# Zeros and ones as a second source for VectorE's one-source operations, and a new order of the calls, in a two-layer transformer kernel

## The chip, the cores and the metric

One Trainium2 chip, eight cores. Each core runs the same program on its own eighth of the batch (8 sequences of 64 tokens, 512 tokens of 128 features) and exchanges nothing with the others. The metric is the device time in microseconds of the slowest core. Differences of about 0.3% can be measured. A profiled execution is one run; its span goes from the first to the last instruction of one core.

## What is computed

The reference, cut to what matters, for `x` and `ctx` of shape (64, 64, 128):

```python
x = x + attention(layernorm(x), ctx, Wq, Wk, Wv)              # 16 heads of 8, softmax over 64 keys
x = x + mix(layernorm(x))                                     # r * (relu(k)**2 @ W_v), shifted tokens
x = x + attention(layernorm(x), ctx, Wq, bq, Wk, bk, Wv, bv) @ Wo.T + bo
x = x + experts(layernorm(x))                                 # 8 experts, the 2 best by softmax of the router
# mix:     xr, xk = blends of x and the token before; r = sigmoid(xr @ W_r); k = xk @ W_k
# experts: gate, up = h @ gate_up[e] + bias; act = (clip(up) + 1) * min(gate, 7) * sigmoid(1.702 * gate)
#          out = sum over e of weight[e] * (act @ down[e] + down_bias[e])
```

Everything is float32; the router and the expert matmuls use a split of each number into a float32r high part and a rest.

## The kernel before

A core's 512 tokens are four tiles of 128 tokens (two sequences each). An attention **run** `i` is one tile in one layer: runs 0 to 3 are layer 0, runs 4 to 7 layer 1. There is no loop around the work. Each engine has a hand-written list of calls (from L918 on), which it carries out strictly in this order; every helper waits on semaphores for its inputs and for the buffer that it overwrites. An engine whose next call has to wait does nothing else, so the order of the lists is the schedule.

A run goes: `scores` (TensorE, L491), `find_max` twice, one for each half of the heads (VectorE, L499), in layer 0 `scale_max` (L505: the negative maxima times the layer norm's factor `rstd`, which comes from GpSimd), `shift` twice (L516 in layer 0, L519 in layer 1), `turn_shifted` twice (TensorE transposes, L525), `exponentiate` twice (ScalarE, L533), `mix_values` (TensorE, L549), `normalise` (VectorE, L557, L559). Then, in layer 0, `add_attention` (L565), `measure_mix` (statistics, L187 and L189), `mix_factor`, `mix_offset` (GpSimd, L193 to L199), `apply_mix` (ScalarE, L203), `turn_mix`, `copy_mix`, `project_mix`, `activate_mix`, `square_mix`, `mix_kv` (L647), `finish_mix` (VectorE, L652, L654). Layer 1 starts with statistics, GpSimd's factor and offset, `turn_tokens`, `project_queries`, `copy_queries`, and ends with `turn_attention`, `project_out`, `add_projected`. Score banks, shifted tiles and probabilities are double: run `i` waits for run `i - 2`.

The experts come last, as 16 units (two halves of 256 tokens, eight experts). Unit 0 to 15: `gate_up_unit` (TensorE, six matmuls, L825 to L827), two activations on ScalarE (for units 0 to 3 `drain_unit` and `activate_gates`, since the Silu table is loaded late), `clip_unit` (GpSimd), `weigh_unit` and `act_unit` (VectorE, L866, L876), `down_unit` (TensorE, L886). `route`, `rank_logits`, `rank_experts`, `weigh_experts` (L762 has the split of the weights), `turn_weights`, `copy_weights` and `spread_weights` make the routing weights.

Preparation: `project_keys` and `project_values`, `build_first_keys`, `build_more_keys` (VectorE: masked keys of tiles 0 and 1), `build_keys` (GpSimd, L351: tiles 2 and 3), `scale_mix_weights` (GpSimd, L264 to L269, needs the `squares` load), `mask_key_bias` (L355), `set_biases` (L273, L274), `set_down_bias` (L278 to L282), `set_select` (L286), `split_hi` and `split_lo` (L299, L303: the expert weights). `hold_clock` issues matmuls of zeros, whose results nobody reads. SP issues the loads in the order keys, first tile of x, near, first values, rest of x, squares, the output bias, gate_up, router, and, after GpSimd has zeroed `w_down_bias` (`zero_rows`), the down bias and `w_down`.

## Time and profile before

| | us |
|---|---|
| time, median of 3 runs (79.23 to 79.47) | 79.44 |
| profiled execution, its own time | 79.28 |
| its span, slowest core (others 76.7 to 77.4) | 77.5 |
| TensorE busy | 68.7 |
| VectorE busy | 59.7 |
| ScalarE busy | 52.0 |
| GpSimd busy | 43.6 |

Times in the rows are microseconds from the start of the span, unless marked ns. PE is TensorE's matmuls, PEld its weight loads (they overlap), DVE VectorE, ACT ScalarE, POOL GpSimd, SPq the queue of SyncE that issues DMAs. A row of the timeline gives start, length, engine, line, operation, output, inputs, shape and count; in brackets stands how long the engine had been idle before and who released it. Matmuls overlap one another, so a busy TensorE is one that always has a matmul in flight.

### The profile page before, as it was taken

How to read it: one execution, taken by the hardware profiler on the slowest of the kernel's cores; microseconds unless marked ns; L12 is line 12 of the kernel's file. 1: busy time of each engine (PE TensorE's matmuls, PEld its weight loads, DVE VectorE, ACT ScalarE, POOL GpSimd, SP SyncE). 2: the span in 40 equal slices, each digit the busy share in tenths (PEclk: the TensorE clock that was granted, in tenths of full speed). 3: DMA queues.
4: the chain of work that ended last, by engine and by line, in shares of the span. 5: the costliest groups of instructions: out<-in, count | busy, mean ns of one | idle time of the engine just before them, and what ended most of it. 6: DMA issues, size and time to landing. Idle time of an engine off the chain costs nothing.

```text
span 77.5 us, 2533 instructions; the slowest of 8 cores (76.7 to 77.5 us)
## 1 busy us (share of the span) xinstructions
PE 68.7 (89%) x958; PEld 54.4 (70%) x958; DVE 59.7 (77%) x190; ACT 52.0 (67%) x137; POOL 43.6 (56%) x96
## 2 busy tenths in 40 slices
PE   3999997969897997979998896899999999999960
PEld 3788472538556784455885355798999999999940
DVE  3818599999999965899972999588598479189950
ACT  4302146898999787969975548999998785757000
POOL 7500389696263255799509939902878899542300
PEclk9999999999999999999999999999999999999999
DMA  1998658500000000000000016100000000000012
GB/s 10 212 192 262 159 76 299 190 9 0 0 13 0 0 4 8 0 0 0 4 8 0 0 23 184 76 8 0 0 0 8 4 0 0 0 0 0 0 52 84
DMA packets 2059, 3.66 MB, mean 47 GB/s; under 512 B 496, under 2 KB 1536, under 8 KB 1920
## 3 DMA queue, kind: packets, MB, share of 16 engines
q1 hardware_dynamic: 1904, 3.31, 15.8%
q10 hardware_dynamic: 144, 0.20, 0.7%
q8 instruction: 7, 0.11, 0.6%
q14 instruction: 4, 0.03, 0.1%
HBM read 3.25 MB, written 0.26 MB: 45 GB/s over the span
## 4 chain that ended last, share of the span: by engine, by line
PE 65%; ACT 14%; DVE 10%; issue 7%; ACTq 0%
PE score_bank L491 7%; PE d_bank L886 5%; PE score_bank L468 5%; PE o_bank L886 5%; PE score_bank L525 4%; ACT probs_t L533 4%; PE o_bank L549 4%; PE c_bank L825 3%; DVE shifted L516 3%; PE score_bank L789 3%; PE score_bank L825 2%; PE c_bank L827 2%; PE score_bank L826 2%; PE c_bank L826 2%; PE score_bank L827 2%
## 5 line engine op out<-in xcount | busy, mean ns | idle before, releaser
L499 DVE TENSOR_REDUCE neg_max<-score_bank 128x8 f32<-128x512 f32 x16 | 10.2, 676 | 1.2 <-PE score_bank L491 1.2
L525 PE MATMUL score_bank<-near_sb,shifted 128*128 128x128 f32 x64 | 9.2, 279 | 1.3 <-DVE shifted L516 1.3
L533 ACT ACTIVATE probs_t<-score_bank 128x512 f32<-128x512 f32 x16 | 9.0, 599 | 1.6 <-PE score_bank L525 1.5
L525 PEld LDWEIGHTS score_bank<-near_sb,shifted 128*128 128x128 f32 x64 | 7.0, 140 | 4.4 <-DVE shifted L516 3.5
L859 POOL TENSOR_SCALAR up_one<-up_one 128x256 f32<-128x256 f32 x16 | 6.8, 423 | 4.7 <-ACT up_one L839 3.8
L866 DVE SCALAR_TENSOR_TENSOR silu<-silu,score_bank 128x256 f32<-128x256 f32 x16 | 6.2, 416 | 3.4 <-PE score_bank L789 3.4
L549 PEld LDWEIGHTS o_bank<-v_bd,probs_t 128*32 128x32 f32 x512 | 5.1, 110 | 3.4 <-ACT probs_t L533 2.3
L193 POOL TENSOR_TENSOR attend_var_eps<-attend_moments,eps 128x1 f32<-128x1 f32 x8 | 1.5, 191 | 10.7 <-DVE attend_moments L189 10.6
L549 PE MATMUL o_bank<-v_bd,probs_t 128*32 128x18 f32 x512 | 5.9, 187 | 1.5 <-ACT probs_t L533 1.2
L876 DVE TENSOR_TENSOR act_e<-silu,up_one 128x256 f32<-128x256 f32 x16 | 6.7, 458 | 0.0
L361 ACT ACTIVATE k_second<-d_bank,masked_bk,keys_sb 128x512 f32<-128x512 f32 x8 | 5.8, 782 | 0.3 <-PE d_bank L324 0.3
L303 POOL TENSOR_TENSOR gu_lo<-w_gate_up,gu_hi 128x256 fp32r<-128x256 f32 x8 | 5.7, 735 | 0.0
L516 DVE SCALAR_TENSOR_TENSOR shifted<-score_bank,attend_rstd,neg_scaled 128x512 f32<-128x512 f32 x8 | 5.6, 741 | 0.1
L519 DVE TENSOR_TENSOR shifted<-score_bank,neg_max 128x512 f32<-128x512 f32 x8 | 5.2, 681 | 0.0
L825 PE MATMUL c_bank<-xm_hi,gu_hi 128*128 128x256 f32 x16 | 4.9, 307 | 0.0
L351 POOL TENSOR_TENSOR k_first<-keys,keys_sb 128x512 f32<-128x512 f32 x4 | 4.0, 1044 | 1.5 <-ACT keys L345 1.5
L825 PE MATMUL score_bank<-xm_hi,gu_hi 128*128 128x256 f32 x16 | 4.8, 303 | 0.0
L468 PE MATMUL score_bank<-zeros 128*128 128x256 f32 x8 | 3.8, 654 | 1.2 <-DVE zeros L229 1.2
L195 POOL TENSOR_TENSOR attend_rstd<-attend_var_eps,minus_half 128x1 f32<-128x1 f32 x8 | 4.4, 553 | 0.6
L886 PE MATMUL o_bank<-w_down,act_e 128*128 128x128 f32 x32 | 4.8, 276 | 0.0
L491 PE MATMUL score_bank<-k_second,q_second 64*64 64x512 f32 x32 | 4.4, 614 | 0.3 <-ACT q_second L462 0.3
L838 ACT ACTIVATE silu<-c_bank,gate_bias 128x256 f32<-128x256 f32 x6 | 2.8, 472 | 2.7 <-PE c_bank L827 2.7
(202 smaller groups left out, 208.6 us busy)
## 6 DMA issues: line engine op xcount, KB each, us to landing
w_gate_up<-in_gate_up SPq DMA_DIRECT2D x1, 1024.0 KB, 11.9
w_down<-in_down SPq DMA_DIRECT2D x1, 512.0 KB, 4.6
near_sb<-in_near SPq DMA_DIRECT2D x1, 448.0 KB, 6.1
w_sq<-in_squares SPq DMA_DIRECT2D x1, 448.0 KB, 10.0
out<-x_sb SPq DMA_DIRECT2D x2, 128.0 KB, 1.7
early_sb<-in_early ACTq DMA_DIRECT2D x1, 192.0 KB, 3.0
x_sb<-in_x_in SPq DMA_DIRECT2D x1, 192.0 KB, 5.8
keys_sb<-in_keys_in SPq DMA_DIRECT2D x1, 146.5 KB, 2.8
```

The costliest lines, as they stand in the source:

```text
L468: pe.matmul(score_banks[1][1][:, 0:2 * P], zeros[:, 0:P], zeros[:], start=True, stop=True)
L491: mm = pe.matmul(score_banks[i % 2][s][tokens, :], q_t[i][rows, tokens], k_bd[i][rows, b], start=True, stop=True)
L499: dve.tensor_reduce(neg_max[:, i, s * HALF:(s + 1) * HALF], by_score(score_banks[i % 2][s][:]), AX.X, ALU.max, negate=True).then_inc(max_d ...
L516: dve.scalar_tensor_tensor(by_score(shifted[i % 2][:, s]), by_score(score_banks[i % 2][s][:]), attend_rstd[:, i:i + 1], neg_scaled[:, i, s ...
L525: mm = pe.transpose(score_banks[i % 2][s][:, n * P:(n + 1) * P], shifted[i % 2][:, s, n * P:(n + 1) * P], ident[:])
L533: act.activation(probs_t[i % 2][:, s * PAIRS:(s + 1) * PAIRS, :], score_banks[i % 2][s][:].rearrange("p (n t) -> p n t", t=P), ACT.Exp, sc ...
L549: mm = pe.matmul(o_bank[tokens, 2 * VW * n:2 * VW * (n + 1)], probs_t[i % 2][:, n, tokens], v_bd[l][:, t, tokens.start // SEQ, n, 0:2 * VW ...
L825: pe.matmul(to, gu_hi[:, w_cols], xm_hi[:, tokens], start=True, stop=False)
L859: pool.tensor_scalar(up_one[k][:], up_one[k][:], LIMIT + 1.0, 1.0 - LIMIT, ALU.min, ALU.max).then_inc(clipped, 1)
L866: dve.scalar_tensor_tensor(silu[:, k], silu[:, k], SILU_LIMIT, SPREAD_BANKS[n % 2][:, (u % 2) * HT:(u % 2 + 1) * HT], ALU.min, ALU.mult).t ...
L876: dve.tensor_tensor(act_e[k][:], silu[:, k], up_one[k][:], ALU.mult).then_inc(act_ready, 1)
L886: mm = pe.matmul(SUM_BANKS[g][:, tokens], act_e[k][:, tokens], w_down[:, e, :], start=False, stop=last and j == HALF_TILES - 1)
```

## The change

It has two parts. **Operands:** VectorE operations with one tensor source (`tensor_scalar`, `tensor_copy`) become operations with two (`scalar_tensor_tensor`, `tensor_tensor`), whose second source is a slice of the tile `zeros`, which was there, or of a new tile `ones` of eight columns. The values stay the same. The statistics of layer 0 get buffers and semaphores of their own (`first_*`), so that the runs of both layers can be counted by tile; lengths and kinds of these operations stay. **Order:** the four lists are permuted. Nothing is added to them or taken away, apart from the one small memset. The core of the diff:

```diff
+        ones = sb("ones", [P, EXPERTS])
...
-        attend_measure, attend_factor, attend_offset, attend_apply, attend_normed, (attend_rstd, attend_rstd_done) = layer_norm("attend", RUNS, xn)
+        first_measure, first_factor, _, _, _, (first_rstd, first_rstd_done) = layer_norm("first", TILES, None)
+        attend_measure, attend_factor, attend_offset, attend_apply, attend_normed, _ = layer_norm("attend", TILES, xn)
...
+            dve.memset(ones[:], 1.0).then_inc(ones_set, 1)
...
         def set_biases(dve):
             gu = cols[:, COL_GU:COLS].rearrange("p (e s) -> p e s", s=2)
-            dve.tensor_scalar(gate_bias[:], gu[:, :, 0], ALPHA, None, ALU.mult).then_inc(biases_ready, 1)
-            dve.tensor_scalar(up_bias[:], gu[:, :, 1], 1.0, None, ALU.add).then_inc(biases_ready, 1)
+            dve.wait_ge(keys_loaded, 16)
+            dve.wait_ge(zeros_set, 1)
+            dve.scalar_tensor_tensor(gate_bias[:], gu[:, :, 0], ALPHA, zeros[:, 0:EXPERTS], ALU.mult, ALU.add).then_inc(biases_ready, 1)
+            dve.wait_ge(ones_set, 1)
+            dve.tensor_tensor(up_bias[:], gu[:, :, 1], ones[:], ALU.add).then_inc(biases_ready, 1)
...
-            dve.tensor_scalar(bias_alpha[:], w_down_bias[:], ALPHA, None, ALU.mult).then_inc(down_bias_ready, 1)
+            dve.scalar_tensor_tensor(bias_alpha[:], w_down_bias[:], ALPHA, zeros[:, 0:D], ALU.mult, ALU.add).then_inc(down_bias_ready, 1)
             dve.wait_ge(down_bias_ready, 1)
-            dve.tensor_copy(bias_hi[:], bias_alpha[:]).then_inc(down_bias_ready, 1)
+            dve.tensor_tensor(bias_hi[:], bias_alpha[:], zeros[:, 0:D], ALU.add).then_inc(down_bias_ready, 1)
...
-            dve.tensor_copy(select[:], keys_sb[:, COL_SELECT:COL_SELECT + EXPERTS]).then_inc(select_ready, 1)
+            dve.wait_ge(zeros_set, 1)
+            dve.tensor_tensor(select[:], keys_sb[:, COL_SELECT:COL_SELECT + EXPERTS], zeros[:, 0:EXPERTS], ALU.add).then_inc(select_ready, 1)
...
-            dve.tensor_scalar(masked_bk[:], mask, cols[:, COL_BK:COL_BK + 1], None, ALU.mult).then_inc(bk_masked, 1)
+            dve.wait_ge(zeros_set, 1)
+            dve.scalar_tensor_tensor(masked_bk[:], mask, cols[:, COL_BK:COL_BK + 1], zeros[:, 0:HALF], ALU.mult, ALU.add).then_inc(bk_masked, 1)
...
+        def measure_first(dve, t):
+            dve.wait_ge(x_rest_loaded if t else x_first_loaded, 16)
+            first_measure(dve, t, t)
+
+        def measure_second(dve, t):
+            dve.wait_ge(mixed_in, t + 1)
+            attend_measure(dve, t, t)
+
+        def apply_second(act, t):
+            attend_apply(act, t, t)
...
-        def scale_max(dve, i):
+        def scale_max(dve, t):
+            i = RUN_OF[0, t]
             dve.wait_ge(max_done, 2 * (i + 1))
-            dve.wait_ge(attend_rstd_done, i + 1)
-            dve.tensor_scalar(neg_scaled[:, i, :], neg_max[:, i, :], attend_rstd[:, i:i + 1], None, ALU.mult).then_inc(max_scaled, 1)
+            dve.wait_ge(first_rstd_done, t + 1)
+            dve.scalar_tensor_tensor(neg_scaled[:, t, :], neg_max[:, i, :], first_rstd[:, t:t + 1], zeros[:, 0:HEADS], ALU.mult, ALU.add).then_inc(max_scaled, 1)
...
-            dve.tensor_copy(w_split[g][:, :, 0, :].bitcast(F32R), w_tok[g][:]).then_inc(chain[g], 1)
+            dve.tensor_tensor(w_split[g][:, :, 0, :].bitcast(F32R), w_tok[g][:], zeros[:, 0:HALF_TILES * EXPERTS].rearrange("p (j e) -> p j e", e=EXPERTS), ALU.add).then_inc(chain[g], 1)
...
             @block.tensor
             def _(pe):
                 warm_up(pe, 4)
+                centre_queries(pe)
                 project_keys(pe, 0)
-                centre_queries(pe)
-                hold_clock(pe, 1)
-                hold_clock(pe, 1)
                 project_first_queries(pe, 0)
                 hold_clock(pe, 1)
                 hold_clock(pe, 1)
+                hold_clock(pe, 1)
+                hold_clock(pe, 1)
+                project_keys(pe, 1)
+                project_values(pe, 0)
                 scores(pe, 0)
-                project_keys(pe, 1)
                 project_first_queries(pe, 1)
                 hold_clock(pe, 1)
                 hold_clock(pe, 1)
-                project_values(pe, 0)
+                project_keys(pe, 2)
+                project_keys(pe, 3)
                 scores(pe, 1)
                 turn_shifted(pe, 0, 0)
                 turn_shifted(pe, 0, 1)
-                project_keys(pe, 2)
-                project_keys(pe, 3)
-                scores(pe, 2)
+                project_values(pe, 1)
                 mix_values(pe, 0)
                 turn_shifted(pe, 1, 0)
                 turn_shifted(pe, 1, 1)
-                project_values(pe, 1)
+                scores(pe, 2)
                 mix_values(pe, 1)
                 scores(pe, 3)
+                turn_mix(pe, 0)
+                project_mix(pe, 0)
+                mix_kv(pe, 0)
+                turn_mix(pe, 1)
                 turn_shifted(pe, 2, 0)
                 turn_shifted(pe, 2, 1)
-                turn_mix(pe, 0)
-                project_mix(pe, 0)
+                project_mix(pe, 1)
                 mix_values(pe, 2)
+                turn_tokens(pe, 0)
                 turn_shifted(pe, 3, 0)
-                mix_kv(pe, 0)
-                turn_mix(pe, 1)
+                mix_kv(pe, 1)
+                project_queries(pe, 0)
                 turn_shifted(pe, 3, 1)
-                project_mix(pe, 1)
+                scores(pe, 4)
                 mix_values(pe, 3)
-                mix_kv(pe, 1)
-                turn_tokens(pe, 4)
-                project_queries(pe, 4)
                 turn_mix(pe, 2)
-                scores(pe, 4)
                 project_mix(pe, 2)
-                turn_tokens(pe, 5)
-                project_queries(pe, 5)
+                turn_tokens(pe, 1)
+                turn_shifted(pe, 4, 0)
+                project_queries(pe, 1)
+                turn_shifted(pe, 4, 1)
                 mix_kv(pe, 2)
                 scores(pe, 5)
                 turn_mix(pe, 3)
-                turn_shifted(pe, 4, 0)
-                turn_shifted(pe, 4, 1)
+                mix_values(pe, 4)
...
                 route(pe, 0)
                 turn_attention(pe, 2)
-                mix_values(pe, 7)
                 gate_up_unit(pe, 0)
                 gate_up_unit(pe, 1)
                 project_out(pe, 2)
+                mix_values(pe, 7)
                 turn_weights(pe, 0)
                 gate_up_unit(pe, 2)
                 turn_attention(pe, 3)
                 gate_up_unit(pe, 3)
+                project_out(pe, 3)
                 spread_weights(pe, 0)
-                spread_weights(pe, 1)
-                project_out(pe, 3)
                 start_sums(pe, 0)
                 gate_up_unit(pe, 4)
+                spread_weights(pe, 1)
+                turn_moe(pe, 2)
+                spread_weights(pe, 2)
                 gate_up_unit(pe, 5)
-                turn_moe(pe, 2)
                 down_unit(pe, 0)
+                turn_moe(pe, 3)
                 down_unit(pe, 1)
-                spread_weights(pe, 2)
+                spread_weights(pe, 3)
...
                 load_exp(act)
                 copy_centred(act)
+                copy_keys(act)
                 copy_first_queries(act, 0)
-                copy_keys(act)
+                place_values(act, 0)
                 copy_first_queries(act, 1)
-                place_values(act, 0)
+                build_second_keys(act, 0)
+                build_second_keys(act, 1)
                 exponentiate(act, 0, 0)
                 exponentiate(act, 0, 1)
-                build_second_keys(act, 0)
-                build_second_keys(act, 1)
                 build_second_keys(act, 2)
                 build_second_keys(act, 3)
+                build_second_keys(act, 4)
...
                 load_silu(act)
                 drain_unit(act, 0)
                 drain_unit(act, 1)
-                copy_weights(act, 0)
                 activate_gates(act, 0)
                 copy_attention(act, 3)
+                copy_weights(act, 0)
                 drain_unit(act, 2)
+                apply_moe(act, 2)
                 drain_unit(act, 3)
-                apply_moe(act, 2)
...
+                zero_rows(pool)
                 zero_values(pool)
-                attend_factor(pool, 0)
+                first_factor(pool, 0)
+                first_factor(pool, 1)
+                scale_mix_weights(pool)
                 build_keys(pool, 2, 0)
                 build_keys(pool, 2, 1)
                 build_keys(pool, 3, 0)
                 build_keys(pool, 3, 1)
-                attend_factor(pool, 1)
-                attend_factor(pool, 2)
-                scale_mix_weights(pool)
                 mix_factor(pool, 0)
                 mix_offset(pool, 0)
-                attend_factor(pool, 3)
+                first_factor(pool, 2)
...
                 split_lo(pool, 3)
-                attend_factor(pool, 6)
-                attend_offset(pool, 6)
-                add_bias(pool, 0)
-                attend_factor(pool, 7)
-                split_lo(pool, 4)
-                attend_offset(pool, 7)
+                attend_factor(pool, 3)
+                attend_offset(pool, 3)
+                moe_factor(pool, 0)
...
+                measure_first(dve, 0)
                 zero_second_values(dve)
                 build_first_keys(dve)
+                measure_first(dve, 1)
+                build_more_keys(dve)
+                find_max(dve, 0, 0)
                 mask_key_bias(dve)
-                set_biases(dve)
-                measure_run(dve, 0)
-                find_max(dve, 0, 0)
                 find_max(dve, 0, 1)
-                build_more_keys(dve)
+                set_more_constants(dve)
                 scale_max(dve, 0)
-                set_more_constants(dve)
                 shift(dve, 0, 0)
                 shift(dve, 0, 1)
-                set_select(dve)
-                measure_run(dve, 1)
-                measure_run(dve, 2)
                 find_max(dve, 1, 0)
                 find_max(dve, 1, 1)
-                measure_run(dve, 3)
                 scale_max(dve, 1)
                 shift(dve, 1, 0)
                 shift(dve, 1, 1)
+                normalise(dve, 0)
+                add_attention(dve, 0)
+                measure_mix(dve, 0)
+                measure_first(dve, 2)
+                measure_first(dve, 3)
                 find_max(dve, 2, 0)
                 find_max(dve, 2, 1)
-                normalise(dve, 0)
-                add_attention(dve, 0)
+                normalise(dve, 1)
                 scale_max(dve, 2)
-                measure_mix(dve, 0)
+                add_attention(dve, 1)
+                measure_mix(dve, 1)
+                find_max(dve, 3, 0)
                 shift(dve, 2, 0)
                 shift(dve, 2, 1)
-                normalise(dve, 1)
-                find_max(dve, 3, 0)
+                finish_mix(dve, 0)
+                measure_second(dve, 0)
                 find_max(dve, 3, 1)
-                add_attention(dve, 1)
-                measure_mix(dve, 1)
                 scale_max(dve, 3)
                 shift(dve, 3, 0)
                 shift(dve, 3, 1)
                 normalise(dve, 2)
-                finish_mix(dve, 0)
-                measure_run(dve, 4)
                 add_attention(dve, 2)
                 measure_mix(dve, 2)
                 finish_mix(dve, 1)
-                measure_run(dve, 5)
-                normalise(dve, 3)
-                add_attention(dve, 3)
-                measure_mix(dve, 3)
+                measure_second(dve, 1)
                 find_max(dve, 4, 0)
                 find_max(dve, 4, 1)
+                normalise(dve, 3)
                 shift(dve, 4, 0)
+                add_attention(dve, 3)
                 shift(dve, 4, 1)
+                measure_mix(dve, 3)
```

The rest of the lists changes places in the same way: in VectorE's and GpSimd's parts for the experts units move by one or two places, `turn_weights(1)` moves from behind `down_unit(6)` to ahead of `gate_up_unit(12)`, and `start_sums(1)` from behind `down_unit(7)` to behind `spread_weights(7)`. `split_hi(0)` and `(1)` come before `copy_mix(1)`.

## Rows read from the trace of the kernel before

**Rows 1.** The profile's page, busy time of each engine over the span

```profile
PE 68.7 (89%) x958; PEld 54.4 (70%) x958; DVE 59.7 (77%) x190; ACT 52.0 (67%) x137; POOL 43.6 (56%) x96
```

**Rows 2.** Windows: length, busy us of PE, PEld, DVE, ACT, POOL; clock, DMA, GB/s

```profile
16.00:24.80 8.80, 7.14 (x173) 5.25 (x169) 8.49 (x25) 8.32 (x18) 4.60 (x13) 1.00 0.02 5
...
50.90:71.10 20.20, 20.16 (x171) 19.77 (x170) 14.96 (x63) 16.40 (x44) 11.96 (x24) 1.00 0.01 2
```

**Rows 3.** Timeline of the opening: start us, us, engine, line, operation

```profile
3.04 0.49 SPq L902 DMA_DIRECT2D w_sq<-in_squares  x1
...
7.38 1.09 PE L491 MATMUL score_bank<-k_first,q_first 64*64 64x512 f32 x8
...
8.40 0.30 PEld L324 LDWEIGHTS d_bank<-near_sb,keys_sb 128*128 128x128 f32 x2 [0.81 <-DMA near_sb<-in_near]
...
9.35 0.48 ACT L345 COPY keys<-d_bank 128x384 f32<-128x384 f32 x1 [2.04 <-PE d_bank L324]
...
11.29 1.09 PE L491 MATMUL score_bank<-k_first,q_first 64*64 64x512 f32 x8
...
16.02 0.74 PE L549 MATMUL o_bank<-v_bd,probs_t 128*32 128x18 f32 x64
```

**Rows 4.** DMA issues: size and us from issue to landing

```profile
w_sq<-in_squares SPq DMA_DIRECT2D x1, 448.0 KB, 10.0
```

**Rows 5.** Timeline, one-source operations of VectorE and the GpSimd work beside them

```profile
9.97 4.05 POOL L351 TENSOR_TENSOR k_first<-keys,keys_sb 128x512 f32<-128x512 f32 x4 [1.50 <-ACT keys L345]
...
11.06 0.98 DVE L505 TENSOR_SCALAR neg_scaled<-neg_max,attend_rstd 128x16 f32<-128x16 f32 x1
...
13.40 0.64 DVE L286 CAST select<-keys_sb 128x8 fp32r<-128x8 f32 x1
...
16.29 1.21 POOL L266 TENSOR_SCALAR w_mix<-w_sq,keys_sb 128x128 f32<-128x128 f32 x2
...
24.35 0.22 DVE L505 TENSOR_SCALAR neg_scaled<-neg_max,attend_rstd 128x16 f32<-128x16 f32 x1
```

**Rows 6.** Timeline, products with two SBUF sources beside GpSimd work

```profile
34.84 1.47 POOL L303 TENSOR_TENSOR gu_lo<-w_gate_up,gu_hi 128x256 fp32r<-128x256 f32 x2
...
34.97 0.29 DVE L652 SCALAR_TENSOR_TENSOR mix_out<-tanh_r,e_bank 128x128 f32<-128x128 f32 x1
...
35.30 0.42 DVE L654 SCALAR_TENSOR_TENSOR x_sb<-mix_out,x_sb 128x128 f32<-128x128 f32 x1
```

**Rows 7.** One line's instructions: duration in ns, min/median/max, first and last start

```profile
L876 DVE TENSOR_TENSOR act_e<-silu,up_one x16: 405/418/679, 56.6 to 73.6; 128x256 f32<-128x256 f32 x16
```

**Rows 8.** Timeline, milestones of the tiles up to the expert stage

```profile
22.41 1.28 DVE L499 TENSOR_REDUCE neg_max<-score_bank 128x8 f32<-128x512 f32 x2
...
23.92 0.29 DVE L187 BATCH_NORM_STATS2 mix_stats<-x_sb 128x6 f32<-128x128 f32 x1
...
24.60 1.41 DVE L516 SCALAR_TENSOR_TENSOR shifted<-score_bank,attend_rstd,neg_scaled 128x512 f32<-128x512 f32 x2
...
28.41 0.74 PE L549 MATMUL o_bank<-v_bd,probs_t 128*32 128x18 f32 x64
...
31.26 1.09 PE L491 MATMUL score_bank<-k_second,q_second 64*64 64x512 f32 x8 [0.15 <-ACT q_second L462]
...
32.06 0.18 DVE L189 BATCH_NORM_AGGREGATE mix_moments<-mix_stats 128x2 f32<-128x6 f32 x1
...
40.24 0.18 DVE L189 BATCH_NORM_AGGREGATE attend_moments<-attend_stats 128x2 f32<-128x6 f32 x1
...
44.69 1.09 PE L491 MATMUL score_bank<-k_second,q_second 64*64 64x512 f32 x8 [0.19 <-ACT q_second L462]
...
49.29 0.58 PE L707 MATMUL e_bank<-w_router,xm_t 128*128 128x96 f32 x4
...
50.79 1.28 ACT L295 ACT_TABLE_LOAD   x1
...
53.07 0.39 PE L825 MATMUL c_bank<-xm_hi,gu_hi 128*128 128x256 f32 x1
```

213 lines of the change are left out of this document (100 added, 113 removed).

## The prediction

> **What bounds the kernel now.** I read the page's totals first: TensorE is busy for 68.7 of 77.5 us, and no other engine comes near [rows 1]. Then the stretches, because that share is an average over unlike stages [rows 2]. From 50.9 to 71.1 us TensorE is busy for 20.16 of 20.20 us: whatever is late at the start of the expert stage is late at the end, since nothing there can be caught up. Before it, in 16.0 to 24.8 us, TensorE has 1.66 us free and VectorE 0.31: that stage is a race of VectorE's in-order queue. So two questions decide: when does the expert stage start, and does a new hole open in it. Last I read the order of time: the opening [rows 3, 4], VectorE against GpSimd [rows 5 to 7], and the milestones of the attention tiles [rows 8]. The granted clock is 1.00 in every stretch that I use [rows 2].
>
> **The operand edits.** Twelve executions change (four `scale_max`, two of `set_biases`, two of `set_down_bias`, `set_select`, `mask_key_bias`, two of `weigh_experts`; plus one memset of 8 columns). Undisturbed, the small one-source form takes 0.22 us [rows 5]. The nearest two-source forms with both sources in SBUF take about 0.29 to 0.42 us at 128 columns [rows 6], an upper bound for tiles of 8 and 16 columns, so each small edit costs between -0.05 and +0.07 us, taken as 0: its length is nearly all fixed. The two 128-wide ones (`set_down_bias`) may cost 0.1 us more each. They lie on VectorE ahead of `finish_mix(2)`.
>
> What can be won is the blocking. `neg_scaled` of run 0 took 0.98 us, against 0.22 us for run 3, and `select` took 0.64 us. Both ended (12.04 and 14.04 us) when a GpSimd product `k_first` ended: the four run from 9.97 to 14.02 us, about 1.01 us each [rows 5]. Together that is 0.76 + 0.42 = 1.2 us on VectorE. If the second source set the operations free of GpSimd, 1.2 us would be the whole prize.
>
> Does it? In [rows 6] the product of one PSUM and one SBUF source at 34.97 us runs beside a GpSimd operation and takes 0.29 us; the next one, at 35.30 us, with both sources in SBUF, takes 0.42 us beside the same GpSimd work. Of the 16 `act_e` products, all of one shape and with both sources in SBUF, the median takes 0.418 us and the longest 0.679 [rows 7]. So two SBUF sources are not free of GpSimd either; here they lost 0.13 to 0.26 us. The Trainium skill (SBUF — State Buffer, "Who interferes with whom") says the same from the other side: a VectorE instruction with two SBUF inputs contends with a GpSimd instruction that reads SBUF, and the second to issue blocks. This speaks against the change; the rows agree. By that rule `zeros` buys nothing wherever GpSimd reads; by the idea of the edit it buys the full 1.2 us. For run 0 the question falls away: in the new order the `k_first` products stand behind `scale_mix_weights`, thus behind the squares, and are not yet running.
>
> **The new order, opening.** `scores(0)` ran at 7.38 us [rows 3]. It now stands behind `project_keys(1)`, whose load waited for `near_sb` until 8.40 us, and `project_values(0)`; and its queries are copied behind `copy_keys`, which began at 9.35 us. 9.35 + 0.48 and a copy of a third of the width (0.27) give 10.1 us: +2.7. `scores(1)`, 11.29 us before, now stands behind `project_keys(2)` and `(3)`, which need the squares: issued at 3.04 us [rows 3], landed 10.0 us later [rows 4], so not before 13.0 us; with two matmuls (0.2 and 0.75 us) it starts at 14.0 to 14.8 us. I take 14.6: +3.3. `mix_values(0)`, 16.02 us before, has both turnings of run 0 and `project_values(1)` ahead (0.9 + 0.9 us after scores that issue until 15.5): 17.3 us, +1.3.
>
> **Catching up on VectorE.** Before, VectorE went from the first shift of run 1 to the end of the last shift of run 3 in 9.3 us, nearly without a gap (the latter ends at 24.60 + 1.41 = 26.0 [rows 8]). Now run 1's shift starts at about 17.3 us, and `finish_mix(0)` (two operations of 0.29 us with their gaps, 0.65 [rows 6]), `measure_second(0)` and the late `measure_first(2)`, `(3)` (0.29 us of statistics and the aggregation behind them, 0.43 to 0.45 us each [rows 8]) stand within it: 17.3 + 9.3 + 2.0 = 28.6. In this stretch GpSimd builds its `k_first` tiles (after the squares and 2.5 us of weight scaling, two pairs like the one of 1.21 us [rows 5]; 16.2 to 20.3 us), so `scale_max(1)` and `add_attention(0)`, both two-SBUF operations, can each wait up to 1.0 us [rows 5]; I take 0.4 for the two. Run 3 is shifted by 29.0 us instead of 26.0.
>
> What that buys: `finish_mix(0)` now precedes the last shift, so `scores(4)` keeps its place, 30.7 to 31.3 us against 31.26 [rows 8].
>
> **Where it is lost.** `mix_values(3)`, 28.41 us before, now stands behind `scores(4)`: about 31.6. On VectorE `normalise(3)` stands behind the maxima of run 4 (1.28 us for a pair [rows 8]), `measure_mix(3)` also behind both shifts of run 4 (1.41): 31.8 (scores of run 4 there) + 1.2 (maxima) + 0.6 (`normalise(3)`) + 0.65 (shift) + 0.3 (`add_attention(3)`) + 0.65 (shift) + 0.4 (statistics) = 35.6 us, against 32.06 + 0.18 = 32.24 [rows 8]. So tile 3 enters the mixing stage 3.4 us late. About half of this is gone again by its next normalisation: `turn_mix(3)` stood behind other work before, too. It now comes at 37.5, `project_mix(3)` at 38.4 and `mix_kv(3)` ends at 41.0 us, so the moments for layer 1's tile 3 come at 42.2 us against 40.42 [rows 8], +1.8. Of that, 0.73 us returns because `split_lo(4)` no longer stands between factor and offset. `turn_tokens(3)` is +1.05, `scores(7)` 45.7 against 44.69, and, through the dense VectorE run of two maxima and two shifts, `route(0)` is 50.35 against 49.29 [rows 8]: +1.05.
>
> `mix_values(7)` has moved behind two expert units, so TensorE may begin them at the old time, about 51 us. That is no gain: `gate_up_unit(2)` needs a bank that ScalarE frees, after ranking, the exponential and the table load of 1.28 us [rows 8], which all hang on `route(0)`. It starts at 54.1 instead of 53.07: +1.05. In the expert stage ScalarE now does `activate_gates(0)`, two copies and only then `drain_unit(2)`, which leaves TensorE a hole of 0.26 us before `gate_up_unit(4)`. `start_sums(1)`, `spread_weights` and `turn_weights(1)` change places with equal work. The last eight down units are untouched. Sum: 77.5 + 1.05 + 0.26 = 78.8 us of span, +1.3. The profiled execution took 79.28 us (0.16 under the median of 79.44), 1.8 us more than its span, so 79.28 + 1.3 = 80.6 us.
>
> Moves at nothing: `zero_rows` (three memsets) goes to the head of GpSimd; `values_set` comes 0.8 us later, and nobody reads before 10 us. It also sets free two small loads and `w_down` on SP's queue 35 us earlier; they stand behind every load that is waited for. If they took bandwidth from the squares, each microsecond would be paid at `scores(1)`. `set_down_bias` comes before `finish_mix(2)`, 0.8 us on VectorE, inside the slack of `mix_kv(2)` within 0.2.
>
> **Rivals.**
> - A, port blocks decide. The `k_first` products of GpSimd meet the two-SBUF operations head on, and blocks of up to 1.0 us fall on `scale_max(1)`, `add_attention(0)` and `scale_max(2)` in the stretch where VectorE has no slack: 1 us more than I took. For: [rows 5 to 7]. Against: which one waits depends on the phase. Time 80.6 + 1.0 = 81.6 us.
> - B, faster. VectorE is relieved of the 1.2 us of blocking, and the early finish of tile 0 gives `scores(4)` 0.6 us of lead, which then reaches `route(0)`. It decides at the moments of mixing tile 3: if they come by 33.8 us, layer 1's tile 3 is not the last any more. Against: `normalise(3)` stands behind the maxima in program order. 79.28 - 0.6 = 78.7 us.
> - C, the change does nothing measurable: late tiles 2 and 3 meet waits that exist anyway (1.6 of 3.4 us are so absorbed already), and the new expert order takes the rest. 79.3 us.
>
> **How the numbers follow.** Forecast with its bounds (squares early or late, port blocks 0 to 0.8 us): 0.60. A: 0.18. B: 0.12. C: 0.10. The likeliest time is 80.6 us. The range reaches to A and, with 79.0, into C: 79.0 to 82.2 us. 0.3% of 79.44 us is 0.24 us, about what a measurement can tell from none. Slower by more than that: the forecast, A, and a little of C, 0.80; same 0.08; faster 0.12.
>
> **What would show it.** Right: first scores near 10.1 us, the second near 14.6, run 3's shifts ending near 29, mixing moments of tile 3 near 35.6, `route(0)` near 50.4, `gate_up_unit(2)` near 54.1, a full TensorE from there. `neg_scaled` of run 0 should be 0.2 us long, that of run 1 longer than it. Wrong: a squares landing before 12 us, run 3 shifted by 27 us, or GpSimd not held by `scale_mix_weights`; then the sum falls towards B.

## The result, and the profile after

The changed kernel took 81.42 us (median of four runs, 80.66 to 82.36), the kernel before 79.38 beside it: a ratio of 1.0172, 95% interval 1.0142 to 1.0201. The ratio put on 79.44 us gives 80.8 us. The profiled execution took 80.85 us, with a span of 79.1. Two of the four runs were in a slower state; ratios, and the counts and means below and in the table, leave such runs out, while the column "us" keeps them, and with them the cores whose granted clock fell are 42 of 176 where nothing fills TensorE's waits (instead of 30 of 152) and 2 of 296 where matmuls of zeros do (instead of none of 240).

The page after: the span with its range, the busy times (they answer [rows 1]), and the head of the chain of waits.

```profile
span 79.1 us, 2537 instructions; the slowest of 8 cores (76.5 to 79.1 us)
...
PE 68.7 (87%) x958; PEld 54.7 (69%) x958; DVE 60.1 (76%) x191; ACT 52.1 (66%) x137; POOL 43.2 (55%) x96
...
PE 50%; DVE 12%; DMA 12%; ACT 12%; issue 6%; SPq 3%; POOL 3%; ACTq 0%; DVEq 0%
```

The work is the same. Two things are new. The chain now begins with a DMA, the squares. And the cores lie 2.6 us apart (76.5 to 79.1), where before they were 0.8 us apart (76.7 to 77.5). The list of cores (span, mean granted clock) says more:

```profile
core 0: 79.1 us, clock 0.978
core 1: 76.9 us, clock 1.000
...
core 3: 77.4 us, clock 1.000
```

One core is slow; the other seven, at 76.5 to 77.4 us, stand where they stood before. The timeline of core 0, for [rows 3], [rows 5] and [rows 8]:

```profile
9.34 1.09 PE L494 MATMUL score_bank<-k_first,q_first 64*64 64x512 f32 x8 [0.80 <-DVE k_first L341]
...
12.18 0.21 DVE L509 SCALAR_TENSOR_TENSOR neg_scaled<-neg_max,first_rstd,zeros 128x16 f32<-128x16 f32 x1
...
12.46 0.49 PE L331 MATMUL d_bank<-keys_sb,w_sq 128*128 128x128 f32 x2 [0.75 <-DMA w_sq<-in_squares]
...
13.53 1.09 PE L494 MATMUL score_bank<-k_first,q_first 64*64 64x512 f32 x8
...
14.99 4.05 POOL L358 TENSOR_TENSOR k_first<-keys,keys_sb 128x512 f32<-128x512 f32 x4
...
16.01 1.06 DVE L509 SCALAR_TENSOR_TENSOR neg_scaled<-neg_max,first_rstd,zeros 128x16 f32<-128x16 f32 x1
...
27.72 1.41 DVE L519 SCALAR_TENSOR_TENSOR shifted<-score_bank,first_rstd,neg_scaled 128x512 f32<-128x512 f32 x2
...
31.25 1.09 PE L494 MATMUL score_bank<-k_second,q_second 64*64 64x512 f32 x8
...
35.82 0.18 DVE L190 BATCH_NORM_AGGREGATE mix_moments<-mix_stats 128x2 f32<-128x6 f32 x1
...
42.61 0.18 DVE L190 BATCH_NORM_AGGREGATE attend_moments<-attend_stats 128x2 f32<-128x6 f32 x1
...
46.39 1.09 PE L494 MATMUL score_bank<-k_second,q_second 64*64 64x512 f32 x8
...
50.73 0.58 PE L710 MATMUL e_bank<-w_router,xm_t 128*128 128x96 f32 x4
```

The two scores, the squares, the block of `neg_scaled` of run 1 beside `k_first`, `scores(4)`, `mix_moments` of tile 3 at 35.82, `scores(7)` and `route(0)`: this core looks much like the forecast. It isn't the common one. Core 3 kept its clock, and its span is 77.4 us in both kernels. The same three milestones there, before:

```profile
31.22 1.09 PE L491 MATMUL score_bank<-k_second,q_second 64*64 64x512 f32 x8 [0.17 <-ACT q_second L462]
...
32.02 0.18 DVE L189 BATCH_NORM_AGGREGATE mix_moments<-mix_stats 128x2 f32<-128x6 f32 x1
...
49.24 0.58 PE L707 MATMUL e_bank<-w_router,xm_t 128*128 128x96 f32 x4
```

and after:

```profile
29.28 1.09 PE L494 MATMUL score_bank<-k_second,q_second 64*64 64x512 f32 x8
...
33.85 0.18 DVE L190 BATCH_NORM_AGGREGATE mix_moments<-mix_stats 128x2 f32<-128x6 f32 x1
...
49.02 0.58 PE L710 MATMUL e_bank<-w_router,xm_t 128*128 128x96 f32 x4
```

`scores(4)` is 1.94 us earlier, mixing tile 3 is 1.83 us later, and the expert stage starts 0.22 us earlier. So the new order gains 1.9 us up to `scores(4)` and gives it back before `route(0)`, a stretch in which tile 3 is late; whether tile 3 is what takes it is tried below (`tile3`, `hybrid`). In this execution the order is worth nothing on an undisturbed core; over more runs such a core is about 0.25 us longer than before (table below).

What made core 0 late stands in its windows (length, busy us of PE, PEld, DVE, ACT, POOL, the granted clock, DMA share, GB/s):

```profile
16.00:22.00 6.00, 5.29 (x158) 2.95 (x157) 5.75 (x15) 5.54 (x12) 4.83 (x10) 1.00 0.02 3
22.00:23.00 1.00, 0.26 (x1) 0.07 (x1) 0.93 (x4) 1.00 (x4) 0.63 (x2) 1.00 0.00 0
23.00:25.00 2.00, 1.21 (x9) 1.02 (x9) 1.97 (x4) 2.00 (x7) 1.00 (x3) 1.00 0.02 4
25.00:28.00 3.00, 3.00 (x15) 2.94 (x16) 2.25 (x8) 2.32 (x7) 0.98 (x3) 0.53 0.03 8
28.00:29.00 1.00, 1.00 (x16) 0.88 (x18) 1.00 (x2) 1.00 (x4) 0.03 (x1) 0.70 0.00 0
```

From 22 to 25 us TensorE is busy for 1.47 of 3 us. The two waits are in the timeline:

```profile
23.06 0.49 PE L633 MATMUL e_bank<-here_before,w_mix 128*128 128x128 f32 x2 [0.80 <-ACT here_before L625]
...
24.95 0.62 PE L650 MATMUL e_bank<-w_sq,k_act 128*128 128x128 f32 x2 [0.73 <-ACT k_act L645]
```

They are `project_mix(0)` and `mix_kv(0)`, both waiting for ScalarE; in the new order nothing stands between them. Then the clock is granted at half, the lower of the two levels (1.2 of 2.4 GHz), with a mean of 0.53 from 25 to 28 us. In [rows 2] it was 1.00. The same 3 us of core 0 before:

```profile
22.00:25.00 3.00, 2.34 (x38) 1.79 (x40) 2.86 (x10) 3.00 (x8) 1.09 (x4) 1.00 0.00 0
```

Between 10 and 73 us TensorE was busy in the old order for at least 2.2 us of every 3, on every core, and no clock fell. Core 0 lost twice: it was 0.89 us behind core 3 at the second scores already (13.53 against 12.64; the squares came last there), and 1.97 us behind at `scores(4)`, 1.71 at `route(0)`. Core 3 had the same two waits, of 0.80 and 0.73 us, and kept its clock. So the late load is worth 0.9 us and the clock 0.8 to 1.1, and the metric takes the slowest of eight cores.

That is not all. Before, the time was 1.79 us more than the longest span on average (1.73 to 1.84 in every run). In a later measurement of the same changed kernel (`after_again`, below) it was 2.17 to 2.93 us more. This part lies outside every core's span, so no row shows what it is. Nor is the slowest core always one whose clock fell: in the nine runs of this order that are compared (here, `order_only`, `after_again`) it is in three.

### The profile page after: what moved, and what is told of

It is laid out like the page before. It is cut to its first block, busy times and chain, and to the rows that moved or that the text cites. A ratio compares the mean times of both kernels' runs of the same rounds, so it can differ in the third digit from the quotient of the medians.

```text
span 79.1 us, 2537 instructions; the slowest of 8 cores (76.5 to 79.1 us)
## 1 busy us (share of the span) xinstructions
PE 68.7 (87%) x958; PEld 54.7 (69%) x958; DVE 60.1 (76%) x191; ACT 52.1 (66%) x137; POOL 43.2 (55%) x96
## 3 DMA queue, kind: packets, MB, share of 16 engines
q1 hardware_dynamic: 1904, 3.31, 15.3%
## 4 chain that ended last, share of the span: by engine, by line
PE 50%; DVE 12%; DMA 12%; ACT 12%; issue 6%; SPq 3%; POOL 3%; ACTq 0%; DVEq 0%
DMA w_sq<-in_squares 12%; PE score_bank L528 7%; PE o_bank L889 5%; PE d_bank L889 5%; PE score_bank L494 3%; DVE shifted L523 3%; PE c_bank L828 3%; PE score_bank L792 3%; ACT k_second L369 2%; PE score_bank L828 2%; PE score_bank L829 2%; PE c_bank L829 2%; PE c_bank L830 2%; PE score_bank L830 2%; ACT v_bd L392 2%
## 5 line engine op out<-in xcount | busy, mean ns | idle before, releaser
L528 PE MATMUL score_bank<-near_sb,shifted 128*128 128x128 f32 x64 | 10.2, 295 | 0.7 <-DVE shifted L519 0.7
L528 PEld LDWEIGHTS score_bank<-near_sb,shifted 128*128 128x128 f32 x64 | 8.0, 152 | 2.8 <-DVE shifted L519 1.9
L879 DVE TENSOR_TENSOR act_e<-silu,up_one 128x256 f32<-128x256 f32 x16 | 7.2, 486 | 0.2 <-POOL up_one L862 0.2
L519 DVE SCALAR_TENSOR_TENSOR shifted<-score_bank,first_rstd,neg_scaled 128x512 f32<-128x512 f32 x8 | 5.6, 744 | 0.2
L494 PE MATMUL score_bank<-k_first,q_first 64*64 64x512 f32 x32 | 4.4, 614 | 0.8 <-DVE k_first L341 0.8
L829 PE MATMUL score_bank<-xm_lo,gu_hi 128*128 128x256 f32 x16 | 4.5, 283 | 0.0
L829 PE MATMUL c_bank<-xm_lo,gu_hi 128*128 128x256 f32 x16 | 4.5, 282 | 0.0
L830 PE MATMUL score_bank<-xm_hi,gu_lo 128*128 128x256 f32 x16 | 4.5, 282 | 0.0
L830 PE MATMUL c_bank<-xm_hi,gu_lo 128*128 128x256 f32 x16 | 4.5, 282 | 0.0
```

The costliest lines, as they stand in the source:

```text
L528: mm = pe.transpose(score_banks[i % 2][s][:, n * P:(n + 1) * P], shifted[i % 2][:, s, n * P:(n + 1) * P], ident[:])
L829: pe.matmul(to, gu_hi[:, w_cols], xm_lo[:, tokens], start=False, stop=False)
L830: mm = pe.matmul(to, gu_lo[:, w_cols], xm_hi[:, tokens], start=False, stop=True)
L879: dve.tensor_tensor(act_e[k][:], silu[:, k], up_one[k][:], ALU.mult).then_inc(act_ready, 1)
```

## The experiments

All times stand beside runs of the kernel before on the same chip. "Clocks" counts the cores, over all compared runs, whose mean granted clock was below 0.99; "kept" is the mean span and the scatter (standard deviation) of the others; "outside" is the mean of the time less the longest span.

| kernel | us | ratio (95%) | clocks | kept | outside |
|---|---|---|---|---|---|
| before (with operands_only, order_only, scores_first, held) | 79.38 | | 0 of 152 | 77.11, 0.33 | 1.79 |
| the change, as above | 81.42 | 1.0172 (1.0142 to 1.0201) | 2 of 16 | 77.35, 0.55 | 1.95 |
| operands_only | 79.44 | 1.0000 (0.9972 to 1.0029) | 0 of 80 | 77.12, 0.32 | 1.84 |
| order_only | 80.57 | 1.0166 (1.0113 to 1.0218) | 3 of 32 | 77.39, 0.44 | 2.66 |
| after_again | 81.2 | 1.0200 (1.0150 to 1.0249) | 4 of 24 | 77.44, 0.52 | 2.49 |
| scores_first | 81.87 | 1.0291 (1.0237 to 1.0344) | 7 of 32 | 77.98, 0.50 | 2.59 |
| psum_bare | 80.77 | 1.0192 (1.0146 to 1.0237) | 14 of 48 | 77.46, 0.32 | 2.43 |
| held_second | 80.39 | 1.0117 (1.0094 to 1.0140) | 0 of 32 | 77.33, 0.42 | 2.19 |
| held | 80.17 | 1.0067 (1.0028 to 1.0107) | 0 of 56 | 77.36, 0.48 | 1.80 |
| psum_pair | 79.94 | 1.0066 (1.0036 to 1.0096) | 0 of 64 | 77.51, 0.35 | 1.85 |
| decoupled | 80.21 | 1.0106 (1.0089 to 1.0123) | 0 of 32 | 78.06, 0.26 | 1.79 |
| tile3 | 80.25 | 1.0103 (1.0086 to 1.0120) | 0 of 24 | 78.07, 0.27 | 1.79 |
| hybrid | 80.85 | 1.0188 (1.0137 to 1.0240) | 0 of 32 | 78.43, 0.43 | 1.85 |
| before_free | 79.0 | 0.9953 (0.9925 to 0.9982) | 0 of 88 | 76.53, 0.38 | 1.93 |

**The operands alone**, on the old order:

```diff
-            dve.tensor_scalar(neg_scaled[:, i, :], neg_max[:, i, :], attend_rstd[:, i:i + 1], None, ALU.mult).then_inc(max_scaled, 1)
+            dve.scalar_tensor_tensor(neg_scaled[:, i, :], neg_max[:, i, :], attend_rstd[:, i:i + 1], zeros[:, 0:HEADS], ALU.mult, ALU.add).then_inc(max_scaled, 1)
...
```

> The kernel before, in its own order, with the two-source operands alone. Theory (the port is still held): neg_scaled of run 0 and select meet the k_first products of GpSimd as before and take about 1.0 and 0.6 us; the time stays within 0.2 us of before (79.2 to 79.6). Rival (the second source frees them): both take about 0.2 us, the first shift starts 0.75 us earlier, and the time falls by up to 0.8 us.

No difference. The timeline of core 0 has the two blocks of [rows 5], at the same length, in the new form:

```profile
10.14 4.04 POOL L357 TENSOR_TENSOR k_first<-keys,keys_sb 128x512 f32<-128x512 f32 x4 [1.67 <-ACT keys L351]
...
11.24 0.98 DVE L512 SCALAR_TENSOR_TENSOR neg_scaled<-neg_max,attend_rstd,zeros 128x16 f32<-128x16 f32 x1
...
13.58 0.63 DVE L292 TENSOR_TENSOR select<-keys_sb,zeros 128x8 fp32r<-128x8 f32 x1
```

A second source in SBUF waits for GpSimd as one did. Hence the loss is the order's.

**The order alone**: the changed kernel with the old one-source operations.

```diff
-            dve.scalar_tensor_tensor(neg_scaled[:, t, :], neg_max[:, i, :], first_rstd[:, t:t + 1], zeros[:, 0:HEADS], ALU.mult, ALU.add).then_inc(max_scaled, 1)
+            dve.tensor_scalar(neg_scaled[:, t, :], neg_max[:, i, :], first_rstd[:, t:t + 1], None, ALU.mult).then_inc(max_scaled, 1)
...
```

> The changed kernel with its one-source operations put back (tensor_scalar and tensor_copy), so the new order alone. Theory (the order carries all of the loss): 80.7 to 81.2 us like the changed kernel, neg_scaled of run 1 again about 1 us long beside the k_first products. Rival (the two-source form costs or gives something): more than 0.4 us away from the changed kernel.

It has the whole loss (1.0166 against 1.0172). `neg_scaled` of run 1 still takes 0.54 to 1.06 us on its eight cores, again the same in both forms.

**Scores(1) ahead of the keys of tiles 2 and 3**, so that it no longer waits for the squares:

```diff
+                scores(pe, 1)
                 project_keys(pe, 2)
                 project_keys(pe, 3)
-                scores(pe, 1)
```

> The changed kernel with scores(1) ahead of project_keys(2) and (3) in TensorE's list, so that only the key projections wait for the squares. Theory (the landing of the squares sets the slowest core's start): scores(1) starts near 11.5 instead of 13.5 us on a core with late squares, the span of that core falls by about 0.8 us, the spread of the cores' spans becomes smaller, and the time falls by 0.5 to 1.0 us. Rival (the landing is hidden, the clock drops are the whole loss): no change beyond 0.3 us, drops as before.

Slower. Scores(1) did come 0.5 us earlier in the mean of the seven undisturbed cores (11.91 against 12.45), and its successors didn't. Two cores show why. On core 3 `neg_scaled` waited through the ends of two of GpSimd's products, on core 5 the rest of x landed at 11.36 us and held VectorE:

```profile
13.37 4.04 POOL L358 TENSOR_TENSOR k_first<-keys,keys_sb 128x512 f32<-128x512 f32 x4
...
15.02 2.42 DVE L509 SCALAR_TENSOR_TENSOR neg_scaled<-neg_max,first_rstd,zeros 128x16 f32<-128x16 f32 x1
```

```profile
11.42 0.29 DVE L188 BATCH_NORM_STATS2 first_stats<-x_sb 128x6 f32<-128x128 f32 x1 [2.65 <-DMA x_sb<-in_x_in]
```

On these two cores, taking the squares off the path brought GpSimd's products and another load onto it. The clock fell on 7 of 32 cores here.

**Matmuls of zeros in the thin stretch**, whose results nobody reads:

```diff
                 turn_mix(pe, 0)
+                fill(pe, 3)
                 project_mix(pe, 0)
+                fill(pe, 3)
                 mix_kv(pe, 0)
```

> The changed kernel with three matmuls of zeros (into columns of c_bank that nobody reads) ahead of project_mix(0) and three more ahead of mix_kv(0), in the two waits of about 0.8 us that come before the granted clock fell to 1.2 GHz at 25.2 us on core 0. Theory (the sparse stretch from 21 to 25 us lets the clock fall in some cores): no core shows a mean granted clock of 0.978, and the time falls by 0.8 to 1.5 us. Rival (the clock is not what makes the slowest core late, late squares are): time within 0.3 us of the changed kernel.

Six matmuls take 1.0 of the 1.7% away. Core 3, the slowest, in the windows of the stretch, beside those of core 0 above:

```profile
23.00:25.00 2.00, 1.94 (x17) 1.66 (x15) 1.73 (x3) 2.00 (x7) 0.92 (x3) 1.00 0.01 4
25.00:28.00 3.00, 2.72 (x82) 2.50 (x81) 2.65 (x8) 2.88 (x10) 1.01 (x3) 1.00 0.01 3
```

No core lost its clock, and the time outside the spans went back to 1.80. The second is the larger part. In the nine compared runs of this order without filling (the first measurement, `order_only`, `after_again`) the longest span is 78.38 us and the time outside 2.44 us, in the mean; in `held` they are 78.04 and 1.80, in the kernel before 77.54 and 1.79. So of 1.5 us the matmuls of zeros take away 0.3 in the spans, where the clock is, and 0.65 outside them, where nothing shows a cause. What is left (0.67%, 0.5 us) is in the spans: kept cores have 77.36 instead of 77.11 us, and they scatter by 0.48 instead of 0.33, so the slowest of eight is 78.0. The load of `w_down`, which the new order issues some 35 us earlier (at 6.9 us on core 0, 45.2 before), is not by itself what lengthens the outside: `held` issues it early too (9.9 us on core 0).

**The changed kernel again**, to see the clock on another chip.

> The changed kernel once more, beside the kernels of this call, to count on how many cores the granted clock drops. Theory: about a third of the cores' executions show 0.978, those spans are about 1.4 us longer than the others, and the slowest core is nearly always one of them; 80.5 to 81.5 us. Rival (the drops seen before were an accident of the chip): no more drops than the kernel before shows, time within 0.5% of it.

Same result. Four cores of 24 lost clock. Core 5 kept it and had 78.6 us, the longest span of its execution: its `neg_scaled` of run 1 took 2.29 us.

```profile
13.30 4.04 POOL L358 TENSOR_TENSOR k_first<-keys,keys_sb 128x512 f32<-128x512 f32 x4
...
15.07 2.29 DVE L509 SCALAR_TENSOR_TENSOR neg_scaled<-neg_max,first_rstd,zeros 128x16 f32<-128x16 f32 x1
```

The products are 1.01 us each and ended at 15.3, 16.3 and 17.3 us; the operation was ready at 15.07 and ended at 17.36. It didn't get in at the first end, nor at the second.

**Held, with VectorE's small operations moved away from GpSimd's products**: scores(1) first, `build_keys` ahead of `scale_mix_weights`, tile 1's statistics later.

```diff
+                scores(pe, 1)
                 project_keys(pe, 2)
...
-                scale_mix_weights(pool)
                 build_keys(pool, 2, 0)
...
                 shift(dve, 0, 1)
+                measure_first(dve, 1)
```

> The changed kernel with the six matmuls of zeros of the run named held, and with the opening freed of late loads: scores(1) ahead of project_keys(2) and (3), build_keys ahead of scale_mix_weights on GpSimd, measure_first(1) behind the shifts of run 0 on VectorE. Theory (the landings of the squares and of the rest of x make the slowest core late): spans of the cores lie closer together (0.33 as in the kernel before instead of 0.49 us), scores(1) near 11.6 us on all, neg_scaled of run 1 about 0.2 us, time 0.3 to 0.8 us under held (79.2 to 79.7). Rival (the opening is hidden by later work): same as held, 80.0.

`neg_scaled` of run 1 is 0.23 us on all cores and the scatter falls to 0.26 us, but the cores are 0.7 us later in the mean (78.06 against 77.36): `scores(4)` stands at 29.6 to 30.2 us. The scatter is bought with mean. Which of the three moves costs the 0.7 us was not separated.

**Held, with tile 3 first**: `mix_values(3)`, `normalise(3)`, `add_attention(3)` and `measure_mix(3)` ahead of run 4's scores and maxima.

```diff
+                mix_values(pe, 3)
                 scores(pe, 4)
-                mix_values(pe, 3)
...
+                normalise(dve, 3)
+                add_attention(dve, 3)
+                measure_mix(dve, 3)
                 find_max(dve, 4, 0)
```

> The kernel held with mix_values(3) ahead of scores(4) on TensorE and normalise(3), add_attention(3), measure_mix(3) ahead of the maxima of run 4 on VectorE. Theory of the prediction (the late tile 3 makes the first layer-1 stage 1.7 us longer, 19.7 instead of 18.0 us from scores(4) to route(0)): the moments of mixing tile 3 come 2 us earlier and route(0) at least 0.5 us earlier than in held. Rival (TensorE then waits with scores(4) for the exponentials of run 3): scores(4) 2 us later, route(0) no earlier, time equal or up to 1 us more.

The rival was right. On core 1:

```profile
31.27 1.09 PE L499 MATMUL score_bank<-k_second,q_second 64*64 64x512 f32 x8
...
32.66 0.18 DVE L190 BATCH_NORM_AGGREGATE mix_moments<-mix_stats 128x2 f32<-128x6 f32 x1
```

In the mean of eight cores tile 3 is 1.2 us earlier than in `held`, `scores(4)` 2.0 us later and `route(0)` 1.0 us later; the kept spans are 0.7 us longer. So moving tile 3 forward is no cure: its late moments are the price of the early run 4.

**Held up to `scores(4)`, then the old order.**

```diff
                 scores(pe, 4)
...
-                turn_shifted(pe, 4, 0)
                 project_queries(pe, 1)
-                turn_shifted(pe, 4, 1)
...
```

> The new order up to scores(4) (with the six matmuls of zeros of held), and from there on the order of the kernel before on all four engines, experts included. Theory (the new opening gives 2 us at scores(4) on a core with early loads, the new order behind it takes 1.7 us and 0.2 us back): route(0) near 47.5 us instead of 48.9, time 78.0 to 79.0 us, below both kernels. Rival (tile 3 is late through the opening itself and not through the order behind scores(4)): route(0) within 0.4 us of held, time 79.5 to 80.2.

My theory fell: 80.85 us. The lead at `scores(4)` (28.6 to 30.2 us on its cores) is gone at `route(0)` (49.5 to 51.1). From `scores(4)` to `route(0)` it takes 21.0 us in the mean of its cores, where `held` takes 19.8 and the kernel before 18.0. The old rest of the lists makes nothing of an early run 4 either, and what takes the 2 us back is not shown.

**The old order with a PSUM operand.** One matmul of zeros behind `project_values(0)` writes zeros into PSUM, `scale_max` reads its second source there, and `set_select` stands behind run 4's shifts.

```diff
+            pe.matmul(c_bank[:, 3 * P:4 * P], zeros[:, 0:P], zeros[:, 0:P], start=True, stop=True).then_inc(zeros_in_bank, 1)
...
-            dve.tensor_scalar(neg_scaled[:, i, :], neg_max[:, i, :], attend_rstd[:, i:i + 1], None, ALU.mult).then_inc(max_scaled, 1)
+            dve.wait_ge(zeros_in_bank, 1)
+            dve.scalar_tensor_tensor(neg_scaled[:, i, :], neg_max[:, i, :], attend_rstd[:, i:i + 1], c_bank[:, 3 * P:3 * P + HEADS], ALU.mult, ALU.add).then_inc(max_scaled, 1)
...
-                set_select(dve)
...
                 shift(dve, 4, 1)
+                set_select(dve)
```

> The kernel before, with its order of calls, and two edits: the maxima of the first four runs (neg_scaled) are scaled with zeros in PSUM as second source, which one matmul of zeros writes behind project_values(0), and set_select stands behind the shifts of run 4. Nothing is left out. Theory (a VectorE operation with one or two SBUF sources waits beside GpSimd's products, one with a PSUM source doesn't): neg_scaled(0) takes 0.2 us instead of 0.98, the 0.64 us of select leave the opening, scores(1) and what hangs on it come up to 0.8 to 1.4 us earlier on cores where the loads don't set it, scores(4) stands 0.3 to 1 us earlier than 31.26, route(0) as much as is left of that, no core's clock falls; 78.6 to 79.2 us. Rival (the loads and ScalarE's copies set the opening, not VectorE): neg_scaled(0) is short but scores(4) stands where it did; 79.4 us, no difference.

Faster than both kernels: 79.0 us, 0.9953. In the middle of the same GpSimd work the operation now takes 0.23 us:

```profile
9.88 4.05 POOL L351 TENSOR_TENSOR k_first<-keys,keys_sb 128x512 f32<-128x512 f32 x4 [1.42 <-ACT keys L345]
...
11.58 0.23 DVE L512 SCALAR_TENSOR_TENSOR neg_scaled<-neg_max,attend_rstd,c_bank 128x16 f32<-128x16 f32 x1 [0.52 <-PE c_bank L474]
...
30.41 1.09 PE L497 MATMUL score_bank<-k_second,q_second 64*64 64x512 f32 x8 [0.15 <-ACT q_second L462]
```

It waited 0.52 us for the matmul of zeros, so its own start is later than in [rows 5]; still `scores(4)` is 0.85 us before [rows 8] (0.65 in the mean of the eight cores), and the mean span falls from 77.17 us (the kernel before on this chip) to 76.53. `select` takes 0.77 us at its new place. Which share this move has in the gain was not separated.

**Held with the PSUM operand** for the first two runs.

```diff
+            no_shift = c_bank[:, 3 * P:3 * P + HEADS] if t < 2 else zeros[:, 0:HEADS]
...
+                zero_bank(pe)
                 project_keys(pe, 2)
```

> The kernel held (the changed kernel with three matmuls of zeros ahead of project_mix(0) and three ahead of mix_kv(0)), with the maxima of the first two runs scaled with zeros in PSUM as second source; the matmuls of zeros now wait for these. Nothing is left out. Theory (part of what the new order loses is the late core on which neg_scaled(1) waits beside k_first's products, 1.06 to 2.4 us): neg_scaled(1) is 0.2 us on all cores, the undisturbed cores' spans scatter less than held's 0.49 us and their mean falls from 77.36 to 77.0 to 77.2; 79.5 to 79.8 us, so still not below the kernel before by more than 0.3%. Rival (the scatter is that of the loads): neg_scaled(1) is short, spans and time stand as with held, 80.2 us.

Half right. The operation is 0.23 us on every core, and the places of `scores(4)` draw together, 28.96 to 29.56 us against 28.11 to 29.80 in held, scatter 0.35 against 0.48. But the mean rose to 77.51, as scores(1) now stands at 12.9 to 13.5 us, 0.6 us later in the mean than in `held`; the matmul of zeros (0.49 us, at 11.8 us on core 3) is in TensorE's queue ahead of the keys and of it. The time is that of held.

**Only the second group of zeros.**

```diff
                 project_mix(pe, 0)
+                fill(pe, 3)
                 mix_kv(pe, 0)
```

> The changed kernel with three matmuls of zeros, all ahead of mix_kv(0); those ahead of project_mix(0) are left out. Nothing else is changed. Theory (the granted clock falls from the second of the two waits of TensorE, the one near 24.2 to 24.95 us): as good as held, 0 to 2 of 80 cores with a lower mean clock, 80.2 us. Rival (the whole thin stretch from 22 us on counts): a lower clock on some 1 in 8 of the cores, as with the halfway filled stretch, and 80.6 to 81 us.

No core lost its clock (0 of 32), with the first wait of TensorE open (on core 4 busy for 0.20 of the microsecond from 22 to 23). On the clock the theory holds. The time is still 1.0117, and the time outside the spans is 2.19 us. (The "halfway filled stretch" of the expectation is no run of this document.)

**The PSUM operand without any filling.**

```diff
                 turn_mix(pe, 0)
-                fill(pe, 3)
                 project_mix(pe, 0)
-                fill(pe, 3)
```

> The changed kernel with one matmul of zeros ahead of project_keys(2), whose PSUM zeros the scaling of the first two runs' maxima reads, and without the two groups of three matmuls of zeros further back. Nothing is left out. Theory (two causes that add: the stretch of 22 to 25 us lets the granted clock of some cores fall, and the port block makes cores late): neg_scaled(1) is 0.23 us on all cores, scores(4) stands within 0.8 us on all of them, and some 1 in 4 of the cores show a mean clock below 0.99, with spans of 78.5 to 78.8 where the others have 77.5; 81 us. Rival (the clock falls only on cores that the port block has put late): no more than 1 in 50 of the cores with a lower clock, and the time of psum_pair, 79.9 us.

With the blocks gone, 14 of 48 cores lost their clock, so the theory holds against its rival. Its details missed in part: `scores(4)` stands at 28.7 to 29.9 us on the cores that kept their clock, 1.2 us apart instead of 0.8, and the spans of the others are 78.1 us in the mean, not 78.5 to 78.8. Core 5, which lost its clock, and below it core 0, which kept it. The first line of each is the 3 us ahead of its own `mix_kv(0)` (24.42 and 23.98 us):

```profile
21.42:24.42 3.00, 1.47 (x10) 1.09 (x10) 2.84 (x8) 3.00 (x9) 1.51 (x4) 1.00 0.01 3
25.00:28.00 3.00, 3.00 (x15) 3.00 (x15) 2.71 (x8) 2.32 (x8) 1.00 (x3) 0.50 0.03 8
```

```profile
20.98:23.98 3.00, 1.48 (x9) 1.09 (x9) 2.85 (x8) 3.00 (x9) 1.52 (x4) 1.00 0.01 3
25.00:28.00 3.00, 2.62 (x82) 2.40 (x80) 2.78 (x8) 2.88 (x11) 1.00 (x3) 1.00 0.01 3
```

Measured so, TensorE is busy for 1.47 to 1.55 of the 3 us on all 40 cores of the five profiled executions without filling, and on 11 of them the clock fell; with three matmuls of zeros (`held_second`) it is 2.14 or 2.15 us, with six (`held`) 2.81 to 2.92. No compared run shows a fall without the thin stretch; but the stretch doesn't decide on which core it falls.

## Why the prediction was right, and where it was not

Direction and size came out: 80.6 us forecast, 80.8 by the ratio. That the size did is largely luck. The sum puts +1.05 us at `route(0)` and +0.26 us behind it on every core; on the seven cores other than core 0 `route(0)` stands at 48.7 us in the mean, against 48.9 before, and the loss came from a clock, a late load, the scatter and the time outside the spans.

- **Operands at nothing, no escape from GpSimd: right.** `operands_only` is at 1.0000, with 0.98 and 0.63 us where [rows 5] have 0.98 and 0.64. The Trainium skill (SBUF — State Buffer, "Who interferes with whom") names the two cases, two SBUF inputs against a reading GpSimd instruction, and at most one outside the two-port modes, which doesn't contend; the 0.98 and, with PSUM, the 0.23 us agree.
- **First scores at 10.1: 9.34 us**, as near landed sooner (the keys were copied at 7.69, not 9.35) and the masked keys then ended last, behind VectorE's `zero_second_values`.
- **Squares not before 13.0, scores(1) at 14.6: wrong.** I took one core's landing for all, though the squares took 7.0 to 10.1 us on the eight cores of the kernel before too. After, the squares landed at 9.7 to 12.5 us on the eight cores, and scores(1) started at 11.9 to 12.8 us on seven of them, 13.53 on core 0. A landing before 12 us was one of my signs of being wrong; it came on those seven cores, and there the sum did fall.
- **Blocks on `scale_max(1)`: mechanism right, size too small.** 0.4 us was allowed for two operations; this one took 0.42 to 1.16 us in the first profile, 0.2 to 0.9 more than the undisturbed 0.22, and up to 2.42 later.
- **`mix_values(0)` at 17.3: 16.47; run 3's shifts end at 29.0: 29.13 on core 0**, but 27.3 to 28.1 on the other seven, where the clock stayed: about 1.2 us too late as the cost of an order.
- **`scores(4)` keeps its place: wrong.** 28.5 to 29.3 us on the seven cores. This is the step that failed: I said that the opening would only catch up, and it gained 2 us.
- **Tile 3 late: right in kind.** Its moments are ready at 36.00 against 35.6 forecast on core 0 (and 42.79 against 42.2 at the next, and `scores(7)` at 46.39 against 45.7), but at 33.2 to 34.0 on the other seven. The bound of rival B, moments by 33.8, was met on three of them by the end of the operation and on six by its start, and `route(0)` is then a little earlier than before, if not by B's 0.6 us (-0.22 us on core 3).
- **`route(0)` +1.05: wrong as an order's cost.** It is 50.73 on core 0 and 48.2 to 49.0 on seven cores, against 49.24 and 49.29 before on cores 3 and 0. What I derived as a delay that all cores share was a late load and a clock at half on one core.
- **`gate_up_unit(2)` follows `route(0)` by 3.75 us** (3.78 before), as taken. **Expert stage +0.26: 0.16 us** (from `route(0)` to the end of the span 28.37 against 28.21 on core 0), and the named hole is not there: from 56 to 76 us TensorE is busy for 19.97 of 20.00.
- **"The granted clock is 1.00 in every stretch" was read and not asked further.** I found two waits of TensorE moved close together and priced them as waits only. The clock and the time outside the spans were in none of my cases.

By `held` against the changed kernel, the clock and the time outside make 1.0 of the 1.7%, the time outside about twice as much as the clock; the last 0.67% is a mean 0.25 us later and the wider scatter. The blocks make part of the scatter: with them gone, the kept cores scatter by 0.35 (`psum_pair`) and 0.32 us (`psum_bare`), with them by 0.44 to 0.55. What the outside time is, and why six matmuls of zeros bring it back to 1.80 while three (2.19) don't, stays open; it is not the fall of the clock, for the two longest of `order_only` (2.91 and 3.09 us) are in runs in which no clock fell.

## What to carry to other kernels

With a metric of the slowest core, look at all cores ahead of any row: the mean core can stand still while the time moves by 2%. Ask of a new order not only whether a wait is longer but whether TensorE's waits come to lie together; a few matmuls of zeros there are cheap to try. And a small VectorE operation was freed from GpSimd by a second source in PSUM (0.23 us), not by one in SBUF (0.98 us, as with one source).
